# Softmax sums over partitions: one f32 matmul with ones in place of two bf16 matmuls of high and low parts

## What was changed

The f32 tiles `csum[0]` and `csum[1]` go straight into one f32 matmul with f32 ones for each half, where two bf16 matmuls with bf16 ones took their high and low parts `zhi` and `zlo`. The making of the parts goes, on GpSimd for half 0 and on VectorE for half 1, and with it the tiles `zhi` and `zlo` and three semaphores. The waits that guarded `zhi` and `zlo` against being overwritten now guard `csum`, at the first block of the next head.

```diff
@@ gpsimd: column_sums @@
             if i == 0:
-                g.wait_ge(g_hl, h)
+                if h >= 1:
+                    g.wait_ge(p_z, 2 * h - 1)
                 g.tensor_tensor(a, cnt[:], e[:, 0:w], op=ADD).then_inc(g_sum, 1)
@@ gpsimd: after the first four steps of a head @@
-            if h >= 1:
-                g.wait_ge(p_z, 2 * h - 1)
-            g.wait_ge(g_sum, 2 * acc_count(h * NS + NS, 0))
-            g.tensor_copy(zhi[0][:], csum[0][:]).then_inc(g_sumh, 1)
-            g.wait_ge(g_sumh, h + 1)
-            g.tensor_tensor(zlo[0][:], csum[0][:], zhi[0][:], op=SUB).then_inc(g_hl, 1)
             column_sums(h, 4)
@@ tensor: sums @@
             if half == 0:
-                t.wait_ge(g_hl, h + 1)
+                t.wait_ge(g_sum, 2 * acc_count(h * NS + NS, 0))
             else:
-                t.wait_ge(v_hl, h + 1)
+                t.wait_ge(v_mrg, h + 1)
             t.wait_ge(v_pvu, 2 * h + half + 1)
-            t.matmul(bank(4 + half), onesb[:], zhi[half][:], start=True, stop=False)
-            t.matmul(bank(4 + half), onesb[:], zlo[half][:], start=False, stop=True).then_inc(p_z, 1)
+            t.matmul(bank(4 + half), onesf[:], csum[half][:], start=True, stop=True).then_inc(p_z, 1)
@@ vector: column_sums @@
             if i == 0:
+                if h >= 1:
+                    v.wait_ge(p_z, 2 * h)
                 v.tensor_scalar(a, e[:, 0:hi - lo], float(NB - 10), None, op0=ADD).then_inc(v_sum, 1)
@@ vector @@
-        def high_low(h):
-            if h >= 1:
-                v.wait_ge(p_z, 2 * h)
+        def merge(h):
             v.wait_ge(g_sum2, acc_count(h * NS + NS, 1))
             v.drain()
             v.tensor_tensor(csum[1][:], csum[1][:], csum2[:], op=ADD).then_inc(v_mrg, 1)
-            v.drain()
-            v.tensor_copy(zhi[1][:], csum[1][:])
-            v.drain()
-            v.tensor_tensor(zlo[1][:], csum[1][:], zhi[1][:], op=SUB).then_inc(v_hl, 1)
@@ vector: after the last step of a head @@
-                    high_low(h)
+                    merge(h)
```

More of the change, by code:

```diff
@@ L219, in build_program @@
     csum = [place(f"csum{i}", (194 + 2 * i) * KIB, 512, F32) for i in range(2)]
-    zhi = [place(f"zhi{i}", (198 + 2 * i) * KIB, 512, BF16) for i in range(2)]
-    zlo = [place(f"zlo{i}", (199 + 2 * i) * KIB, 512, BF16) for i in range(2)]
     xin = [place(f"xin{i}", o * KIB, D, F32)
@@ L285, in build_program @@
     g_sum2 = sem("g_sum2")
-    g_sumh = sem("g_sumh")
-    g_hl = sem("g_hl")
     g_acc = sem("g_acc")
@@ L310, in build_program @@
     v_mrg = sem("v_mrg")
-    v_hl = sem("v_hl")
     v_z = sem("v_z")
```

## What the kernel has to compute

```python
def _L0_attn_ref(x, Wq, Wk, Wv, Wo):
    B, T, _ = x.shape                      # 4, 2048, 2048
    H = 16
    Dh = Wq.shape[1] // H                  # 128
    q = (x @ Wq).reshape(B, T, H, Dh)
    k = (x @ Wk).reshape(B, T, H, Dh)
    v = (x @ Wv).reshape(B, T, H, Dh)
    scores = jnp.einsum('bthd,bshd->bhts', q, k)
    mask = jnp.tril(jnp.ones((T, T), dtype=scores.dtype))
    scores = scores * mask
    attn = jax.nn.softmax(scores / T ** 0.5, axis=-1)
    out = jnp.einsum('bhts,bshd->bthd', attn, v).reshape(B, T, H * Dh)
    return out @ Wo

x = x + _L0_attn_ref(_layernorm(x, axis=-1), Wq, Wk, Wv, Wo)
x = x + _L0_ffn_ref(_layernorm(x, axis=-1), w13, w2, norm_w)
```

## Where the time went without the edit

| | |
|---|---|
| time, median of 3 runs | 1739.25 us (1737.61 to 1790.32) |
| profiled execution: time, span of the slowest core | 1739.67 us, 1738.1 us |
| TensorE matmul busy | 1693.6 us (97%) |
| VectorE busy | 986.6 us (57%) |
| ScalarE busy | 509.3 us (29%) |
| GpSimd busy | 496.3 us (29%) |
| chain that ended last, by engine | PE 90%, DMA 6%, DVE 2% |
| mean granted TensorE clock, 8 cores | 0.994 to 0.996 |

### Profiler output for the unedited kernel

One profiled execution on the slowest core, in us unless ns is written; L12 is line 12 of the kernel. 1 busy time (PEld: TensorE's weight loads), 2 busy tenths in 40 slices (PEclk: granted clock), 3 DMA queues, 4 the chain that ended last, 5 costly groups with the idle time before them and its releaser, 6 DMA issues.

```text
span 1738.1 us, 26465 instructions; the slowest of 8 cores (1733.3 to 1738.1 us)
## 1 busy us (share of the span) xinstructions
PE 1693.6 (97%) x8346; PEld 794.7 (46%) x8510; DVE 986.6 (57%) x1534; ACT 509.3 (29%) x760; POOL 496.3 (29%) x521
## 2 busy tenths in 40 slices
PE   8999999999999999999989999999999799999999
PEld 4454444444444444444434444444444344444444
DVE  5734444444444457778976766767667459661001
ACT  3543333333333334412224344343444220000000
POOL 2023444344434445620023333333333220000000
PEclk9999999999999999999999999999999999999999
DMA  9831114111411145295244445444454719479221
GB/s 223 267 53 22 25 25 74 24 25 25 74 25 25 25 81 91 61 182 194 98 83 87 93 78 97 78 93 89 81 98 79 133 34 166 147 134 171 78 78 49
DMA packets 27206, 155.06 MB, mean 89 GB/s; under 512 B 3264, under 2 KB 3520, under 8 KB 12480
## 3 DMA queue, kind: packets, MB, share of 16 engines
q0 software_dynamic: 14832, 118.53, 36.4%
q1 hardware_dynamic: 12096, 34.30, 5.6%
q10 hardware_dynamic: 144, 0.52, 0.1%
HBM read 239.36 MB, written 16.78 MB: 147 GB/s over the span
## 4 chain that ended last, share of the span: by engine, by line
PE 90%; DMA 6%; DVE 2%; issue 1%; DVEq 1%; POOL 0%; ACT 0%; ACTq 0%; POOLq 0%
PE PS L888 26%; PE PS L613 18%; PE PS L929 17%; PE PS L604 10%; PE PS L787 5%; PE PS L835 3%; PE PS L756 3%; DMA xin<-xt 2%; PE PS L726 2%; DMA wo<-wo 2%; PE PS L724 2%; DMA slab<-w 2%; DVE bst L1099 1%; PE PS L772 0%; PE PS L654 0%
## 5 line engine op out<-in xcount | busy, mean ns | idle before, releaser
L613 PE MATMUL PS<-lnx,wqk 128*128 128x512 bf16 x1504 | 350.3, 379 | 1.6
L929 PE MATMUL PS<-w2s,arena 128*128 128x512 bf16 x1380 | 302.9, 379 | 1.5
L604 PE MATMUL PS<-wv_sb,lnx 128*128 128x512 bf16 x1000 | 233.5, 379 | 7.0 <-DVE lnx L1092 5.8
L613 PEld LDWEIGHTS PS<-lnx,wqk 128*128 128x128 bf16 x1536 | 149.1, 98 | 170.5
L929 PEld LDWEIGHTS PS<-w2s,arena 128*128 128x128 bf16 x1408 | 137.6, 98 | 166.4 <-issue 0.6
L472 POOL TENSOR_TENSOR csum<-csum,eb 128x512 f32<-128x512 f32 (+3 forms) x112 | 120.9, 1079 | 232.8 <-ACT eb L992 231.2
L992 ACT ACTIVATE eb<-PS 128x1024 bf16<-128x1024 f32 x192 | 154.5, 807 | 50.0 <-DVE PS L1184 40.8
L535 POOL TENSOR_TENSOR sqacc<-sqacc,sq 128x512 f32<-128x512 f32 x86 | 112.5, 1309 | 183.5 <-ACT sq L1013 177.1
L604 PEld LDWEIGHTS PS<-wv_sb,lnx 128*128 128x128 bf16 x1024 | 98.4, 98 | 119.6 <-issue 10.1
L1286 DVE TENSOR_TENSOR arena<-PS,rt 128x512 bf16<-128x512 f32 x88 | 60.8, 691 | 155.6 <-ACT rt L1022 92.7
L888 PE MATMUL PS<-xqfm,slab 128*128 128x512 bf16 x598 | 139.1, 384 | 6.6 <-DVE slab L1319 6.0
(11 more groups left out here) (146 smaller groups left out, 1959.4 us busy)
## 6 DMA issues: line engine op xcount, KB each, us to landing
slab<-w POOLq DMA_DIRECT2D x44, 1024.0 KB, 8.8
w2s<-w POOLq DMA_DIRECT2D x16, 1408.0 KB, 20.9
wqk<-wqk POOLq DMA_DIRECT2D x16, 1024.0 KB, 10.1
xin<-xt POOLq DMA_DIRECT2D x15, 1024.0 KB, 29.1
wo<-wo POOLq DMA_DIRECT2D x4, 2048.0 KB, 16.7
x1s<-xt SPq DMA_DIRECT2D x8, 1024.0 KB, 5.4
x1sp<-x1s SPq DMA_DIRECT2D x8, 1024.0 KB, 4.9
ot<-x1sp SPq DMA_DIRECT2D x32, 256.0 KB, 5.9
```

Of the source, the lines that this page charges most:

```text
L604: ins = t.matmul(bank(pb), lnx[:, c * T + b * 128:c * T + b * 128 + 128], wv[:, c * 512:c * 512 + 512], start=(c == 0), stop=(c == DC - 1))
L613: ins = t.matmul(bank(pb), wqk[a % 2][:, w0 + c * 128:w0 + c * 128 + 128], lnx[:, c * T + b * 512:c * T + b * 512 + 512], start=(c == 0), ...
L929: ins = t.matmul(bank(b), arena[:, f * TQ + hf * 512 + j * 128:f * TQ + hf * 512 + j * 128 + 128], w2s[slot][:, (f % 11) * 512:(f % 11) * ...
```

## A guess before measuring

TensorE was taken to bound the kernel in the attention heads; from a median of 1739.25 us, 32 x 0.43 = 13.8 us of longer sums less some 0.7 us at the last head gave about 1752 us, between 1747 and 1756.

## On the chip

The kernel now needs 0.71% more time.

The kernel after the change takes 1751.12 us (median) against 1739.25 us before: ratio 1.0071, 95% interval [1.0058, 1.0085], or 12.3 us of 1739 (10 to 15). The ratio leaves out executions in which the cores of one die show a lower granted clock and take longer, so it differs a little from that of the two medians. The median after lies 0.9 us under the forecast of 1752 and within its range.

What follows compares the result with a forecast made beforehand.

Steps and rivals of the forecast that it cites:

- TensorE bounds the heads: Attention heads, 140 to 740 us: TensorE busy 596.8 of 600 us, so every longer matmul moves all that follows.
- the strongest way in which the time would not have risen: Less VectorE and GpSimd work closes TensorE's 6.3 us idle (140-770 us), gaps absorb longer matmuls: 1740 us; no separate chance.
- The price of one sum: Each of 32 sums in the heads: f32 matmul 0.86 us against bf16 pair 0.43 us, so 0.43 us longer; 13.8 us.
- the work taken off VectorE and GpSimd is worth nothing before the last head: All heads: two GpSimd and two VectorE operations removed per head; saving off the path except at the last head's end.
- The term of the last head: End of last head: VectorE's chain about 1 us shorter, part of TensorE's 0.37 us wait returned; some 0.7 us subtracted.
- the step that said that GpSimd holds nothing up: Heads, 140 to 740 us: GpSimd, busy 267 of 600 us, holds TensorE up by no more than its 3.2 us idle.
- that wait the prediction had seen: End of last head: TensorE waits 0.37 us before the output projection; VectorE's shorter chain could give back a part.

## Afterwards

### Why the prediction was right, and which of its steps were not

The change costs 12.3 us (ratio 1.0071, interval 1.0058 to 1.0085), and the cause is one thing: the f32 matmul holds TensorE for 0.86 us where the bf16 pair held it for 0.43 us, 32 times, on an engine that has nothing to wait for in the heads. The forecast was 1752 us; 1751.12 us were measured. The steps that missed are small: with the terms as measured (13.6 us of price, 1.3 us given back) the sum of the prediction would have been 1751.6 us.

- **That TensorE bounds the heads was right, and more so than it said.** It put TensorE's idle time from 140 to 740 us at 3.2 us, read from a core whose trace lacks matmul records (3047 of them beside 3105 weight loads). On a core with all records the kernel before idles for 0.05 us of those 600. So the strongest way in which the time would not have risen, that the longer matmuls fall into gaps of TensorE, found no gap to speak of before the end of the last head.

- **The price of one sum was right.** It was read from an f32 matmul of the same shape that the kernel has in a later stage, from start to start of neighbours: 0.86 us, with hidden weight loads. In place, 30 sums take 12.74 us longer, 0.425 us each; and with every f32 matmul issued twice the kernel takes 1778.61 us, 27.5 us more, 0.86 us for each of 32. The two records of 592 ns that one f32 matmul leaves add up to 1.18 us, and bf16 records of 379 ns overlap as well: neither is the price. The granted clock was 1.00 in this stretch before and after. The Trainium skill ("FP8 and Floating Point Precision", section "TensorE Precision Notes") has true FP32 as 4 passes through the array; the trace agrees, with 0.86 us against 0.43 / 2 = 0.215 us for a bf16 matmul of the same shape.

- **That the work taken off VectorE and GpSimd is worth nothing before the last head was right.** With the f32 matmul in place and all the parts still made, the first 30 sums take 611.07 us, as without them, though GpSimd is 34 us and VectorE 5 us busier from 140 to 740 us (254.6 and 296.8 us against 220.8 and 291.9). With no parts made and a bf16 pair kept, on the upper halves of the f32 sums, the kernel takes 1739.55 us, ratio 0.9999 (0.9989 to 1.0010).

- **The term of the last head was sized too small, and put down to the wrong engine.** The prediction gave back 0.7 us there, from VectorE's shorter chain. In truth 32 x 0.425 = 13.6 us of price come out as 12.3 us from the first sum to the matmul behind the last (612.47 us before, 624.78 us after, on one core): 1.3 us come back. 0.75 us of it lie between the sum of half 0 of the last head and the output projection, where TensorE waits for the last exponentials, and there the step that said that GpSimd holds nothing up failed. In the last head of the kernel before GpSimd makes the parts first and only then the copy that starts `csum2`, so that its additions come late and without a pause. GpSimd before the change, core 5:

```profile
735.12 0.61 POOL L504 CAST zhi<-csum 128x512 bf16<-128x512 f32 x1
735.87 1.41 POOL L506 TENSOR_TENSOR zlo<-csum,zhi 128x512 bf16<-128x512 f32 x1
737.23 1.07 POOL L469 CAST csum<-eb 128x512 f32<-128x512 bf16 x1
738.45 8.41 POOL L472 TENSOR_TENSOR csum<-csum,eb 128x512 f32<-128x512 f32 x7
```

  ScalarE waits for that copy, and shorter without the parts (1.42 against 0.70 us). ScalarE before the change, core 5 (in brackets its idle time and what ended it):

```profile
738.40 1.02 ACT L992 ACTIVATE eb<-PS 128x1024 bf16<-128x1024 f32 x1 [1.42 <-POOL csum L469]
739.95 1.02 ACT L992 ACTIVATE eb<-PS 128x1024 bf16<-128x1024 f32 x1 [0.52 <-DVE PS L1184]
```

  But this wait does not reach TensorE: the next exponential starts 0.37 us after the start of half 0's sum before (739.95 to 739.58) and after (753.11 to 752.74). What reaches it are GpSimd's late additions, by way of VectorE, which adds up `csum[1]` beside them and has the mask for the next scores behind that. An addition of GpSimd, VectorE's beside it and the mask, before and then after the change, core 5:

```profile
741.57 1.16 POOL L472 TENSOR_TENSOR csum<-csum,eb 128x512 f32<-128x512 f32 x1
741.91 1.36 DVE L1138 TENSOR_TENSOR csum<-csum,eb 128x512 f32<-128x512 f32 x1 [0.45 <-issue]
743.20 0.42 DVE L1184 TENSOR_TENSOR PS<-PS,masks_sb 128x256 f32<-128x256 f32 x1
...
754.33 1.15 POOL L468 TENSOR_TENSOR csum<-csum,eb 128x512 f32<-128x512 f32 x1 [1.04 <-ACT eb L982]
755.15 0.89 DVE L1130 TENSOR_TENSOR csum<-csum,eb 128x512 f32<-128x512 f32 x1
756.14 0.43 DVE L1170 TENSOR_TENSOR PS<-PS,masks_sb 128x256 f32<-128x256 f32 x1
```

  VectorE's addition ends 0.55 us after the one that GpSimd runs meanwhile, in both traces. GpSimd's ends 3.15 us after the start of half 0's sum before and 2.74 us after the change. So the mask starts 3.62 us after that start before and 3.40 us after, and the last product with the values 6.31 and 6.15 us, although the sum itself is 0.43 us longer. With the f32 matmul and all the parts made both stand at 3.62 and 6.31 us, as before the change. That is 0.59 of the 0.75 us; the other 0.16 us lie between that product and the output projection (0.39 against 0.23 us), and no run shows why. With VectorE's parts alone put back the whole stretch is as short as after the change (6.40 against 6.38 us on this core), so it is GpSimd's parts that count. The remaining 0.54 us were behind the last sum, where the next matmul started 0.97 us after the pair with a slot of 0.43 us, and TensorE waited 0.37 us for `att`; that wait the prediction had seen.

- **Who gives this back is not the relief alone.** With the longer matmul alone, parts still made, 0.9 of the 1.3 us come back already (625.2 us from the first sum to the matmul behind the last, against 612.5 us and 13.6 us of price): TensorE comes later, and what it waited for is ready. With the relief alone and a bf16 pair, which itself takes 0.3 us longer over all sums, the same stretch falls from 612.5 us to 611.5 us, so 1.25 us come back (1.1 us on most other cores). The two ways close the same gap, so they do not add; in the change as made, the relief is worth 0.4 us (625.2 us with the parts made, 624.8 us without).

### What to carry to other kernels

Where TensorE has no gap, a few operations that make bf16 parts for it, on engines with time to spare, cost next to nothing (0.4 us in all here), and the f32 matmul that spares them costs its extra 0.43 us each time. Read such a price from start to start of neighbouring matmuls, on a core whose matmul count matches its weight loads: otherwise missing records look like idle time that could hide the price. A wait at the end of a stage can be closed by making the consumer later or the producer earlier; count it once. And a wait seen beside the path, as ScalarE's 1.42 us here, is worth something only if the next start behind it moves.

### What the runs showed of the hardware

A bf16 matmul whose moving columns lie 4 bytes apart (every other bf16 of an f32 tile) is a little slower than one that reads them side by side: its record is 387 ns against 379 ns, and 30 pairs took 0.26 us longer. Each of the two weight-load records of an f32 matmul (128 x 128) took 190 ns against 98 ns for a bf16 one, and the loads stayed hidden: 0.86 us from start to start is four times the 0.215 us of a bf16 matmul.

An addition of VectorE that starts during an addition of GpSimd is held up by it here. On core 5 of the kernel before, most of VectorE's 128 x 512 f32 additions to `csum[1]` took 0.69 us; the 26 that began during one of GpSimd's took 0.8 to 1.6 us, and each ended 0.55 us after GpSimd's.
